# Two attention layers and two expert layers on eight cores: reordering the tail of the first attention

**Profiler page.** One profiled execution on the slowest core, in us unless ns is written; L12 is line 12 of the kernel. 1 busy time (PEld: TensorE's weight loads), 2 busy tenths in 40 slices (PEclk: granted clock), 3 DMA queues, 4 the chain that ended last, 5 costly groups with the idle time before them and its releaser, 6 DMA issues.

```text
span 183.0 us, 3181 instructions; the slowest of 8 cores (181.7 to 183.0 us)
## 1 busy us (share of the span) xinstructions
PE 174.1 (95%) x1162; PEld 116.3 (64%) x1162; DVE 110.6 (60%) x287; ACT 116.4 (64%) x218; POOL 51.4 (28%) x70
## 2 busy tenths in 40 slices
PE   7799999999999999999999999999999999899892
PEld 2334454354445555659999996787767776647892
DVE  2299999999951301492313234898668475384894
ACT  3539898889979797466373556467856564515530
POOL 4039996899960000004845030000000000000000
PEclk9999999999999999999999999999999999999999
DMA  5978930000003300568400000244100000000000
GB/s 102 254 187 263 360 151 4 4 2 0 0 5 135 123 4 0 172 247 158 100 4 0 0 0 4 48 95 96 21 4 0 0 0 4 0 0 4 2 0 29
DMA packets 4119, 11.80 MB, mean 64 GB/s; under 512 B 488, under 2 KB 1800, under 8 KB 3464
## 3 DMA queue, kind: packets, MB, share of 16 engines
q1 hardware_dynamic: 4104, 11.60, 22.3%
HBM read 9.09 MB, written 0.13 MB: 50 GB/s over the span
## 4 chain that ended last, share of the span: by engine, by line
PE 79%; DVE 8%; ACT 5%; DMA 3%; issue 2%; SPq 0%; DVEq 0%; ACTq 0%
PE ps L117 17%; PE ps L106 16%; PE ps L1186 8%; PE ps L1448 7%; PE ps L624 5%; PE ps L1425 5%; PE ps L717 4%; PE ps L679 4%; DMA keys<-in_keys 3%; PE ps L588 2%; PE ps L1412 2%; PE ps L1413 2%; ACT L879 1%; PE ps L1729 1%; DVE e1all L1605 1%
## 5 line engine op out<-in xcount | busy, mean ns | idle before, releaser
L117 PE MATMUL ps<-zeros 128*128 128x512 bf16 x172 | 45.2, 396 | 1.2 <-DVE zeros L1043 1.2
L117 PEld LDWEIGHTS ps<-zeros 128*128 128x128 bf16 x172 | 15.8, 101 | 21.4 <-issue 7.2
L941 ACT ACTIVATE e1all<-ps,minv 128x512 f32<-128x512 f32 x32 | 20.4, 698 | 4.0 <-DVE minv L1061 4.0
L106 PE MATMUL ps<-XnTp,W1p 128*128 128x256 f32 x150 | 21.7, 290 | 0.4 <-ACT XnTp L1215 0.3
L1514 ACT ACTIVATE e1all<-e1all,mn 128x768 f32<-128x768 f32 x16 | 15.0, 939 | 10.9 <-DVE mn L1605 10.7
L1113 DVE BATCH_NORM_STATS2 bst<-e1all 128x6 f32<-128x512 f32 x32 | 20.4, 680 | 0.7 <-ACT e1all L941 0.5
L106 PEld LDWEIGHTS ps<-XnTp,W1p 128*128 128x128 f32 x150 | 18.8, 189 | 1.5 <-ACT XnTp L1215 0.8
L1061 DVE TENSOR_REDUCE minv<-ps 128x2 f32<-128x1024 f32 x16 | 19.3, 1211 | 0.7 <-PE ps L624 0.7
L1221 ACT ACTIVATE e1all<-ps,late 128x256 f32<-128x256 f32 x32 | 12.5, 474 | 10.0 <-PE ps L106 10.0
L444 POOL TENSOR_TENSOR W1p<-W1raw,W1p 128x512 fp32r<-128x512 f32 (+1 forms) x10 | 15.5, 1548 | 0.8
L1186 PE MATMUL ps<-W,e1all 128*128 128x128 f32 x128 | 15.5, 276 | 0.0
(11 more groups left out here) (231 smaller groups left out, 306.8 us busy)
## 6 DMA issues: line engine op xcount, KB each, us to landing
W1raw<-in_eW SPq DMA_DIRECT2D x2, 1024.0 KB, 16.1
W<-in_eW SPq DMA_DIRECT2D x2, 1024.0 KB, 13.1
W1raw<-in_up SPq DMA_DIRECT2D x1, 1152.0 KB, 6.3
e1all<-in_wod SPq DMA_DIRECT2D x1, 832.0 KB, 8.5
e2all<-in_wqkv SPq DMA_DIRECT2D x1, 768.0 KB, 10.8
Kc<-e2all SPq DMA_DIRECT2D x2, 384.0 KB, 4.5
keys<-in_keys SPq DMA_DIRECT2D x1, 516.5 KB, 6.3
Kc<-Kc SPq DMA_DIRECT2D x1, 384.0 KB, 4.2
```

Source lines behind the costliest of these rows:

```text
L106: mm = nc.tensor.matmul(out, lhsT(i), rhs(j), start=(n == 0), stop=(n == len(PASSES) - 1))
L117: nc.tensor.matmul(t["ps"][:, bank, :], t["zeros"][:, 0:P], t["zeros"][:, :], start=True, stop=True)
L941: a = nc.scalar.activation(t["e1"][h % NE1ST][:, q, :], ps[:, 2 * (h % 2) + q, :], ACT.Exp, scale=-1.0, bias=t["minv"][h // GH][:, h % SID ...
```

**Timings so far.**

| what | value |
|---|---|
| time, median of 3 runs | 184.76 us (184.21 to 184.86) |
| the profiled execution's own time | 184.82 us |
| its span, slowest core | 183.0 us (cores 181.7 to 183.0) |
| PE busy | 174.1 us (95%) |
| PE weight loads busy | 116.3 us (64%) |
| ScalarE busy | 116.4 us (64%) |
| VectorE busy | 110.6 us (60%) |
| GpSimd busy | 51.4 us (28%) |
| chain that ended last | PE 79%, VectorE 8%, ScalarE 5%, DMA 3%, issue 2% |
| mean granted TensorE clock | 0.997 to 1.000 by core |

**Computes.**

```python
def _L0_xattn_ref(query, key, value, ...):      # 16 heads of 8
    Q, K, V = ...                                # linear, split into heads
    qk = einsum('bhqd,bhkd->bhqk', Q, K)
    t = exp(log_t)[..., None]                    # one temperature per head, from a small MLP on features of qk
    attn = softmax(qk / (2.0 * t), axis=-1)
    out = einsum('bhqk,bhkd->bhqd', attn, V)
    return _linear(out, Wo, bo)

def _L0_ffn_ref(x, rms_w, gate_w, W1, b1, W2, b2):   # 8 experts, the best one per token
    xn = x * rsqrt(mean(x * x) + EPS) * rms_w
    scores = softmax(einsum('btd,ed->bte', xn, gate_w))
    ye = silu(xn @ W1[e] + b1[e]) @ W2[e] + b2[e]     # of the best expert
    return ye * max(scores)

x = x + _L0_xattn_ref(_layernorm(x), ctx, ctx, ...)
x = x + _L0_ffn_ref(_layernorm(x), ...)
x = x + _L1_xattn_ref(ctx, _layernorm(x), mask, ...)  # keys from layernorm(ctx) @ Wkv, 8 heads of 64
x = x + _L1_ffn_ref(_layernorm(x), ...)
```

**Patch.** In the tail of the first attention:

- The last head's exponential is done in two halves of 512 columns, each with its own signal; the last quad's values product waits for the first half before its first two key tiles and for the second half before the others.
- PE transposes the first quad's output ahead of the last values product and the other three behind it.
- Of the four keys products one stays ahead of the output product and three come behind it (before: two and two).
- ScalarE copies the high part of the first keys behind the copy of the normalised output, the second ahead of the root, and the third and fourth behind the high part of the experts' input (before: two ahead of the output's copy, one ahead of the root, one behind the Silu table load).
- VectorE takes the low part of the third keys behind the low part of the experts' input (before: ahead of it).
- Ahead of the experts three products of zeros are issued in place of six.

```diff
--- before.py
+++ after.py
@@ -327,7 +327,7 @@
     x_stats x_root x_scale xn_ready w1c_ready bo_added xt_mm xt_ready k_mm k_high k_ready q_mm q_high q_ready v_mm v_out bq_ready k_whole q_whole
     c_stats c_scales cn_ready ct_mm ct_out lv_ready
     s1_mm s1_min e1_ready e1_used max_mm max_out max_rows0 max_rows1 f_ready first_sums features m1_mm g1 m2_mm g2 m3_mm
-    logt_limits logt_ready invt_ready t_ready s2_mm e2_ready pv_mm ot0_out ot0_mm on_ready on_mm on_out wo0_mm x1_ready
+    logt_limits logt_ready invt_ready t_ready s2_mm e2_half e2_ready pv_mm ot0_out ot0_mm on_ready on_mm on_out wo0_mm x1_ready
     v1_mm v1_out k1_mm k1_high k1_low masked_ready wqkv_split
     x1_stats x1_root x1_scale xn1_ready xt1_mm xt1_high xt1_low gw_split l0_mm shifted0 exps0 gates0 gt_mm gt_out bias_mm
     w1_split h_mm h_out y_mm y_added x2_ready
@@ -701,7 +701,11 @@
     def values(k, tiles=range(KT)):
 
         if tiles[0] == 0:
-            pe.wait_ge(s["e2_ready"], SIDE * (k + 1))
+            if k < QUADS - 1:
+                pe.wait_ge(s["e2_ready"], SIDE * (k + 1))
+            else:
+                pe.wait_ge(s["e2_ready"], H0 - 1)
+                pe.wait_ge(s["e2_half"], 1)
             if k == 0:
                 pe.wait_ge(s["v_out"], 1)
 
@@ -712,6 +716,8 @@
 
                 pe.wait_ge(s["v1_out"], NV1)
         for j in tiles:
+            if k == QUADS - 1 and j == KT // 2:
+                pe.wait_ge(s["e2_ready"], H0)
             for g in range(SIDE):
                 h = SIDE * k + g
                 mm = nc.tensor.matmul(ps[g * WIDE:(g + 1) * WIDE, values0_bank(k), 0:SQ], t["V0"][:, j, h, :], t["e2"][h % NE2][:, j, :],
@@ -835,13 +841,11 @@
         values(k, range(1))
         score2_pair(g + 4 * k + 2)
         values(k, range(1, KT))
-    for k in range(QUADS - 1):
+    output_transposes(0)
+    values(QUADS - 1)
+    for k in range(1, QUADS):
         output_transposes(k)
-    values(QUADS - 1)
-
     keys1(0)
-    output_transposes(QUADS - 1)
-    keys1(1)
 
     pe.wait_ge(s["on_ready"], 1)
     for q in range(QT):
@@ -854,8 +858,8 @@
     for q in range(QT):
         mm = nc.tensor.matmul(ps[:, 2 + q, 0:P], t["OnT"][:, q * P:(q + 1) * P], t["woT"][:, :], start=False, stop=True)
     mm.then_inc(s["wo0_mm"], 1)
-    keys1(2)
-    keys1(3)
+    for m in range(1, IC):
+        keys1(m)
 
 
 NV1 = 2
@@ -894,6 +898,12 @@
 def inverse_temperature(t, i):
 
     return t["invt"][:, :] if i else t["ps"][:, 7, 2 * P:2 * P + GH]
+
+
+def high_keys1(act, nc, t, s, m):
+
+    act.wait_ge(s["k1_mm"], m + 1)
+    nc.scalar.copy(t["Kc"][0][:, m, 0:SK], t["ps"][:, K1_BANK[m], :]).then_inc(s["k1_high"], 1)
 
 
 def attention0_scalar(act, nc, t, s, dram):
@@ -959,6 +969,11 @@
         if g >= NE2:
             act.wait_ge(s["pv_mm"], (g - NE2) // SIDE + 1)
         b, c = s2_banks(g)[0], column(g)
+        if g == H0 - 1:
+            for x, done in enumerate((s["e2_half"], s["e2_ready"])):
+                nc.scalar.activation(t["e2"][g % NE2][:, 2 * x:2 * x + 2, :].rearrange("p j q -> p (j q)"), ps[:, b + x, :], ACT.Exp,
+                                     scale=t["tscale"][:, c:c + 1]).then_inc(done, 1)
+            return
         nc.scalar.activation(t["e2"][g % NE2][:, :, :].rearrange("p j q -> p (j q)"),
                              ps[:, b:b + 2, :].rearrange("p a b -> p (a b)"), ACT.Exp,
                              scale=t["tscale"][:, c:c + 1]).then_inc(s["e2_ready"], 1)
@@ -978,11 +993,6 @@
         act.wait_ge(s["logt_limits"], 3)
         act.wait_ge(s["logt_ready"], i + 1)
         nc.scalar.activation(inverse_temperature(t, i), t["logt"][:, :], ACT.Exp, scale=-1.0, bias=t["limits"][:, 2:3]).then_inc(s["invt_ready"], 1)
-
-    def high_keys1(m):
-
-        act.wait_ge(s["k1_mm"], m + 1)
-        nc.scalar.copy(t["Kc"][0][:, m, 0:SK], ps[:, K1_BANK[m], :]).then_inc(s["k1_high"], 1)
 
     for h in range(H0):
         exps1(h)
@@ -1017,14 +1027,12 @@
         if g == H0 - LAG:
             inverse(1)
     load_table(nc, t, ACT.Sqrt, 4)
-    high_keys1(0)
-    high_keys1(1)
     act.wait_ge(s["on_mm"], 1)
     nc.scalar.copy(t["OnT"][:, :], ps[:, 7, 0:SQ]).then_inc(s["on_out"], 1)
-    high_keys1(2)
+    high_keys1(act, nc, t, s, 0)
+    high_keys1(act, nc, t, s, 1)
     root(act, nc, t, t["r1"], t["mv"][:, :, 1], s["x1_stats"], s["x1_root"], 1.0 + RMS_EPS, 1)
     load_table(nc, t, ACT.Silu, 5)
-    high_keys1(3)
 
 
 def attention0_vector(dve, st, nc, t, s):
@@ -1149,7 +1157,7 @@
 
 def experts0_tensor(pe, nc, t, s):
     ps = t["ps"]
-    keep_busy(nc, t, 6, 6)
+    keep_busy(nc, t, 3, 6)
     pe.wait_ge(s["xn1_ready"], 1)
     for i in range(QT):
         mm = nc.tensor.transpose(ps[:, 7, i * P:(i + 1) * P], t["Xn"][:, i, :], t["ident"][:, :])
@@ -1213,6 +1221,8 @@
     act.wait_ge(s["late_loaded"], 16)
     act.wait_ge(s["xt1_mm"], 1)
     nc.scalar.activation(t["XnTp"][0][:, :], ps[:, 7, 0:SQ], ACT.Identity, scale=t["rmsw"][:, :]).then_inc(s["xt1_high"], 1)
+    for m in range(2, IC):
+        high_keys1(act, nc, t, s, m)
     for e in range(E0):
         for f in range(FC):
             act.wait_ge(s["h_mm"], (e * FC + f) // 2 + 1)
@@ -1262,11 +1272,11 @@
     inverse_root(dve, nc, t["rstd"], t["r1"], s["x1_root"], s["x1_scale"])
     normed(dve, nc, t, t["Xn"], t["X"], t["mv"], t["rstd"], QT, s["x1_scale"], s["xn1_ready"])
     low_keys1(1)
-    low_keys1(2)
     dve.wait_ge(s["late_loaded"], 16)
     dve.wait_ge(s["xt1_high"], 1)
     nc.vector.scalar_tensor_tensor(t["XnTp"][1][:, :], ps[:, 7, 0:SQ], t["rmsw"][:, :], t["XnTp"][0][:, :].bitcast(F32), ALU.mult,
                                    ALU.subtract).then_inc(s["xt1_low"], 1)
+    low_keys1(2)
     low_keys1(3)
     router_weights(dve, st, nc, t["gwT"], t["gwp"], s["gw_split"])
     router_weights(dve, st, nc, t["rw"], t["rwp"], s["rw_split"])
```

**After the run.** The edit hardly moved the run time (-0.43%).

| what | before | changed |
|---|---|---|
| time, median of 13 executions each, taken side by side | 184.67 us | 183.83 us |
| ratio of the times, 95% interval | | 0.9957 (0.9947 to 0.9968) |
| span of the profiled execution, slowest core | 183.0 us | 182.1 us |
| ScalarE busy | 116.4 us | 116.3 us |
| PE busy | 174.1 us | 173.4 us |

The kernel became 0.4% faster, some 0.8 us, inside the forecast range. Executions in which some cores ran longer at a lower granted clock (one of the 13 of the changed kernel, 205.3 us) do not count in the ratios.

A forecast was written before the change was run, and what follows sets the result against it. A chain through PE, VectorE and ScalarE from the last exponential to the experts' first products sets the end. Gains of 0.8 and 0.35 us, less 0.4, net 0.7 to 0.75: 184.0 us, range 183.5 to 184.7.

The forecast's parts named there:

- The last values product stood behind two waits side by side: First attention's tail, PE: with half the exponential and two transposes ahead, the last values product starts 0.7 us sooner.
- The last transposes no longer wait behind a keys product: First attention's tail, PE: the last transposes follow VectorE's copy at once instead of a keys product, gaining 0.1 to 0.2 us.
- Without the fourth keys copy the experts' input can be split sooner behind the table load: ScalarE, behind the table load: without the fourth keys copy, the split of the experts' input starts about 0.35 us sooner.
- The two keys subtractions on VectorE make PE wait for the router's weights: VectorE, ahead of the router: two subtractions of 0.68 us delay the router's weights, giving back about 0.4 us.
- What the chain gains reaches the end: Experts: PE runs them without a visible gap, so the chain's gain, net 0.7 to 0.75 us, should reach the end.
- The strongest way to end slower: Second keys copy holds root and table load by 0.57 us, router's wait grows to 1 us: 185.3 us; slower overall 0.08.

**Why the prediction was right, and which sizes were off.**

The main cause of the gain is the tail of the first attention: counted from the start of the last exponential, the softmax sums are inverted 0.69 us sooner (4.42 to 3.73), and the issue of the output's transfer ends 0.71 us sooner (111.53 to 110.82). The measured ratio is 0.9957, about 0.8 us. The prediction said 184.0 us against 184.76, a gain of 0.7 to 0.75, and 183.83 was measured. Its steps:

- **The last values product stood behind two waits side by side, the whole exponential and six transposes, and both shorten. Right, and tested both ways.** The product's first piece is recorded 1.33 us from the start of the exponential before, and 0.79 with the change. With the exponential whole again it started at 1.18, and 0.40 us of the gain were lost; with the six transposes put back ahead it started at 1.33, and 0.56 us were lost. At VectorE's copy of the product the change gains 0.55 us (3.33 to 2.78): the halves by themselves bring nothing of it (3.33), the shorter row of transposes 0.16 (3.17), and 0.39 comes only with both.
- **Its size: forecast 0.7, measured 0.55.** The forecast counted the product from 71.07, where the chain has the end of the transposes; its first piece is recorded at 71.00, so 0.07 was not there to gain. And I had taken the end of the first half, at 0.65 to 0.70 us, as the start of the product. The half was done at 0.69, but the first weight load came at 0.76 and the first piece at 0.79, when the two transposes had just ended (0.78). Which of the two waits ended last there is not shown, and a shorter first piece was not tried.
- **What the forecast left out: a third wait among the six transposes.** The last two of them waited 0.20 us for VectorE's copy of the third quad. Moving them behind the product took that wait away with them.
- **The last transposes no longer wait behind a keys product: forecast 0.1 to 0.2, measured 0.13.** The four transposes that moved behind the product fit into the time of the last copy (0.42 us), where a keys product of 0.90 did not. From the start of that copy to the reciprocal it was 1.08 us and became 0.95; with the six transposes put back ahead, 0.13 us was what stayed of the gain. This step and the product's were forecast as 0.8 and came to 0.69.
- **Without the fourth keys copy the experts' input can be split sooner behind the table load: forecast 0.35, measured 0.34** (the gain grows from 0.69 at the sums to 1.03 at the split). Moving the two late copies alone, with the tail as before, gave the same 0.34.
- **The two keys subtractions on VectorE make PE wait for the router's weights: forecast 0.4, measured 0.30.** In the changed kernel PE ran 1.44 us of the experts' first product and stopped at 81.37, and the weight load of the router's product names the split of the gate weights as its releaser. With that split moved ahead of the two subtractions the stop was gone and all 0.3 us reached the end (the output's transfer at 110.52 against 110.82). So moving the late copies was worth 0.05 net, and the change left 0.3 us lying there.
- **What the chain gains reaches the end: right.** Past the router the gain stays at 0.73, 0.72, 0.71.
- **The strongest way to end slower did not come.** It had the second keys copy, now fed by a product behind the output product, hold the root. The root started 0.035 us behind the end of the statistics with that copy in front of it, and no sooner with no copy there at all.

The two errors, 0.11 too much in the tail and 0.1 too much at the router, cancelled; that the sum was better than its terms was luck. Between the 0.71 of the traces and the 0.8 of the times lies no more than the interval, 0.6 to 1.0 us.

Whether six products of zeros ahead of the experts in place of three would have cost the gain was not tried. The rows let one estimate it: the six took 1.47 us before and the three take 0.82, from 77.56, and the transposes of the normalised input start at 78.27, as soon as VectorE has it ready (78.22). Three more products of zeros would hold these transposes, and the experts' input with them, back by about 0.6 us. So issuing fewer of them is, by this estimate, part of what lets the gain through.

**What to carry to other kernels.**

When a wait is released by one engine, look for a second wait of nearly the same length beside it (here 1.18 and 1.33 us): shortening one buys little until the other goes too, and undoing each by itself shows it. Work used to fill another engine's latency has to be shorter than that latency: four transposes fitted behind a copy of 0.42 us, a product of 0.90 did not. And what is moved off the path lands in some queue: see what small thing stands behind it there, as the gate weights did behind two subtractions.

**What the runs showed of the hardware.**

Two exponentials of 512 columns took 0.69 us each but 1.26 together, since the second starts before the first is reported done; splitting cost 0.14 us against the whole exponential (1.12). The Trainium skill gives, on the page "ScalarE: Activation LUTs", section "What ACT_TABLE_LOAD costs", 280 ns + 0.833 ns per column for a tile with a bias operand of one value per partition; as an estimate by it, 707 and 1,133 ns for these two widths. Here the scale is such an operand, and the trace agrees within 3%.

The page "Perfetto Trace Analysis" of the Trainium skill, section "Optimizing Scalar/DVE Operations", says that where ScalarE and VectorE are not saturated but make other engines wait, breaking up instructions may let work complete sooner. Both sides of that condition show here, with ScalarE busy for 64% of the span: with two transposes in front, the halves brought the start of the product from 1.18 us (whole exponential) to 0.79; with six in front, where ScalarE was not what PE waited for, the same halves left it at 1.33.

The load of the Silu table took 1.28 us (77.28 to 78.56) and the next activation, a small one that nothing reads, started at 78.57.
